# Two transformer layers with three-part attention scores: each query or key projection leaves PSUM once, in fp32, and VectorE makes its first bf16 part

## The diff under test

For each of a projection's two banks ACT wrote the first bf16 part and the fp32 copy, both from PSUM. Now ACT writes only the fp32 copy, and DVE casts the first part from it in SBUF before it subtracts. A semaphore orders cast and subtraction, and the durations of `QK` on ACT and `SPLIT` on DVE in the model are set anew, so that the list of pieces is laid out with other numbers.

```diff
-ON_ACT = {"S": 0.98, "FLIP": 0.58, "TR": 1.55, "QK": 2.76, "FC1": 1.9, "OUT": 0.6, "TABLE": 1.3}
-ON_DVE = {"F": 0.63, "V": 0.69, ..., "LN": 2.3, "SPLIT": 2.2}
+ON_ACT = {"S": 0.98, "FLIP": 0.58, "TR": 1.55, "QK": 1.38, "FC1": 1.9, "OUT": 0.6, "TABLE": 1.3}
+ON_DVE = {"F": 0.63, "V": 0.69, ..., "LN": 2.3, "SPLIT": 2.9}
...
-        s_r1, s_p2, s_p3 = sem("rest_done"), sem("part2_done"), sem("part3_done")
+        s_p1, s_r1, s_p2, s_p3 = sem("part1_done"), sem("rest_done"), sem("part2_done"), sem("part3_done")
...
                                 eng.wait_ge(s_, count)
-                            eng.activation(parts[:, i % N_PARTS, 0, 0:nt], ps[:, sbank(n) + c, 0:nt], ACT.Identity,
-                                           bias=cols[:, col + c:col + c + 1])
                             last = eng.activation(rest(i)[:, 0:nt], ps[:, sbank(n) + c, 0:nt], ACT.Identity,
                                                   bias=cols[:, col + c:col + c + 1])
                         last.then_inc(s_sfree, 1)
...
                     eng.wait_ge(s_sfree, s_no["QK", a, which, b] + 1)
                     for i in (job, job + 1):
+                        eng.tensor_copy(parts[:, i % N_PARTS, 0, 0:nt], rest(i)[:, 0:nt]).then_inc(s_p1, 1)
+                    for i in (job, job + 1):
+                        eng.wait_ge(s_p1, i + 1)
                         eng.tensor_tensor(rest(i)[:, 0:nt], rest(i)[:, 0:nt], parts[:, i % N_PARTS, 0, 0:nt], ALU.subtract)\
                             .then_inc(s_r1, 1)
```

More of the change, by code:

```diff
@@ L88 @@
          "MG": 1.74}
-ON_ACT = {"S": 0.98, "FLIP": 0.58, "TR": 1.55, "QK": 2.76, "FC1": 1.9, "OUT": 0.6, "TABLE": 1.3}
-ON_DVE = {"F": 0.63, "V": 0.69, "OP": 0.69, "FC2": 0.42, "MV": 0.4, "MG": 1.4, "MAX": 0.25, "INVERT": 0.25, "LN": 2.3, "SPLIT": 2.2}
+ON_ACT = {"S": 0.98, "FLIP": 0.58, "TR": 1.55, "QK": 1.38, "FC1": 1.9, "OUT": 0.6, "TABLE": 1.3}
+ON_DVE = {"F": 0.63, "V": 0.69, "OP": 0.69, "FC2": 0.42, "MV": 0.4, "MG": 1.4, "MAX": 0.25, "INVERT": 0.25, "LN": 2.3, "SPLIT": 2.9}
 ON_POOL = {"LN": 6.3, "MAX": 1.6, "SPLIT": 2.4, "DIVIDE": 1.3, "PRE": 2.4}
```

## The program it belongs to

```python
# layer 1
h = layernorm(x, ln1_g, ln1_b)
q, k, v = split(h @ in_proj_w.T + in_proj_b, 3)
x = x + attend(q, k, v) @ out_proj_w.T + out_proj_b
q = layernorm(x, ln2_g, ln2_b) @ cq_w.T + cq_b
k, v = ctx @ ck_w.T + ck_b, ctx @ cv_w.T + cv_b
x = x + attend(q, k, v) @ co_w.T + co_b
x = x + gelu(layernorm(x, ln3_g, ln3_b) @ ff1_w.T + ff1_b) @ ff2_w.T + ff2_b
# layer 2: x0, x1 are the halves of x; shifts, scales and gates come from the first two context rows
x_i = x_i + gate * mha(modulate(ln(x_i)))                    # self-attention in each half
x_0, x_1 = x_0 + gate * mha_cross(x_0, x_1), x_1 + gate * mha_cross(x_1, x_0)
x_i = x_i + gate * mlp(modulate(ln(x_i)))

def attend(q, k, v):            # 16 heads of 16
    return softmax(q @ k.T / 4) @ v
```

## Where the time went without the edit

| what | before |
|---|---|
| median of three runs | 2796.93 us |
| profiled execution, its own time | 2792.2 us |
| span of the profile | 2790.4 us |
| PE busy | 2629.9 us (94%) |
| DVE busy | 2004.3 us (72%) |
| ACT busy | 1692.1 us (61%) |
| POOL busy | 388.0 us (14%) |
| granted TensorE clock, mean | 0.98 |

### Profiler output for the unedited kernel

The page is one execution under the profiler, slowest core; times in us unless marked ns, Lnnn a source line. Parts: engine busy times, 40 slices in busy tenths (PEclk is TensorE's granted clock), DMA queues, the critical chain, the costliest instruction groups (busy, mean ns, idle before and its releaser), DMA issues. The chain is left out here.

```text
span 2790.4 us, 38418 instructions
## 1 busy us (share of the span) xinstructions
PE 2629.9 (94%) x14012; PEld 990.2 (35%) x14012; DVE 2004.3 (72%) x3485; ACT 1692.1 (61%) x1905; POOL 388.0 (14%) x578
## 2 busy tenths in 40 slices
PE   4799999999999999999999999999999999999995
PEld 2423232232232232353353343443333333444344
DVE  3697788888888778857857766767778778675821
ACT  2045666666666666666666666666666656666661
POOL 2200101010010010011202111212121121101201
PEclk9789999999999999999999999999999999999998
DMA  4511311112112122112212112222222222111100
GB/s 139 156 40 33 112 47 50 53 42 57 51 40 60 44 55 63 44 38 61 48 30 63 46 34 69 54 79 70 68 70 59 73 62 68 52 46 50 36 16 12
DMA packets 192506, 159.94 MB, mean 57 GB/s; under 512 B 55744, under 2 KB 181184, under 8 KB 192320
## 3 DMA queue, kind: packets, MB, share of 16 engines
q1 hardware_dynamic: 189456, 153.57, 20.2%
q10 hardware_dynamic: 2864, 3.93, 0.4%
HBM read 120.57 MB, written 27.10 MB: 53 GB/s over the span
## 5 line engine op out<-in xcount | busy, mean ns | idle before, releaser
L993 DVE TENSOR_REDUCE mx<-ps 128x1 f32<-128x512 f32 (+1 forms) x2880 | 1793.7, 678 | 454.8 <-PE ps L765 449.6
L915 ACT ACTIVATE E<-ps 128x1024 f32<-128x1024 f32 (+1 forms) x1440 | 1424.9, 1024 | 727.0 <-PE ps L751 707.7
L765 PE MATMUL ps<-K,Q 96*128 96x512 bf16 (+1 forms) x3072 | 942.8, 370 | 14.9 <-DVE mx L993 9.6
L751 PE MATMUL ps<-Q,K 99*128 99x512 bf16 (+1 forms) x2880 | 866.5, 383 | 38.7 <-ACT hid L959 25.1
L784 PE MATMUL ps<-E,V 128*17 128x512 f32 (+1 forms) x5760 | 761.6, 601 | 34.1 <-ACT E L915 29.5
L765 PEld LDWEIGHTS ps<-K,Q 96*128 96x128 bf16 x3072 | 285.1, 97 | 639.8 <-DVE mx L993 333.3
L751 PEld LDWEIGHTS ps<-Q,K 99*128 99x128 bf16 (+1 forms) x2880 | 236.6, 98 | 655.1 <-ACT E L915 360.7
L784 PEld LDWEIGHTS ps<-E,V 128*17 128x17 f32 (+1 forms) x5760 | 96.1, 95 | 269.0 <-ACT E L915 181.2
L1167 POOL CAST mp<-nm 128x16 bf16<-128x16 f32 x64 | 16.3, 255 | 1090.7 <-DVE nm L1000 1090.7
L957 ACT ACTIVATE parts<-ps,cols 128x512 bf16<-128x512 f32 (+1 forms) x64 | 43.3, 676 | 164.9 <-PE ps L816 161.3
L1186 POOL TENSOR_TENSOR parts<-hid,parts 128x512 bf16<-128x512 f32 (+1 forms) x64 | 74.4, 1182 | 368.1 <-DVE parts L1041 368.1
(11 more groups left out here) (81 smaller groups left out, 1041.1 us busy)
## 6 DMA issues: line engine op xcount, KB each, us to landing
K<-k_parts SPq DMA_DIRECT2D x1056, 64.0 KB, 2.2
Q<-q_parts SPq DMA_DIRECT2D x384, 64.0 KB, 2.3
q_parts<-parts SPq DMA_DIRECT2D x32, 384.0 KB, 2.9
k_parts<-parts SPq DMA_DIRECT2D x30, 384.0 KB, 2.9
aT<-O SPq DMA_DIRECT2D x256, 32.0 KB
inverse<-inverses SPq DMA_DIRECT2D x64, 128.0 KB
xs<-in_x SPq DMA_DIRECT2D x4, 512.0 KB, 11.7
ff<-in_ff SPq DMA_DIRECT2D x2, 1024.0 KB, 7.0
```

The source lines that it names most:

```text
L751: last = eng.matmul(ps[0:u.KW[s], sbank(n) + i, :], K[0:KQ + KM, slot, hd, at:at + u.KW[s]], Q[0:KQ + KM, v % N_QUERIES, hd, :], start=Tru ...
L765: last = eng.matmul(ps[:, rbank(n), i * u.KBW[kb]:(i + 1) * u.KBW[kb]], Q[0:KQ, v % N_QUERIES, hd, qt * P:(qt + 1) * P], K[0:KQ, qn % N_QU ...
L915: eng.activation(E[0:u.KW[s], gs % N_EXP, 2 * p:2 * p + 2, :], ps[0:u.KW[s], sbank(n):sbank(n) + 2, :], ACT.Exp, scale=SCALE).then_inc(s_s ...
L993: eng.tensor_reduce(to, of, AX.X, ALU.max).then_inc(s_rfree, 1)
```

## Measured

Faster: a run takes 0.57% less time than it did.

The changed kernel takes 2779.41 us (median of four runs, 2776.94 to 2782.45) where the kernel before, run beside it, takes 2795.66 us: 16.3 us less, a ratio of 0.9943 with a 95% interval of 0.9926 to 0.9960. Measured a second time, beside other runs of before, it took 2779.9 us against 2794.3 us, a ratio of 0.9951 (0.9936 to 0.9966). The profiled execution took 2782.45 us, the slowest of its four, and its span is 2780.6 us.

What follows compares the result with a forecast made beforehand. PE, busy 94% of the span, was taken to bound the kernel. At most 22 us off its waits for ACT, half of it coming back, left 11 us: 2796.9 - 11 = 2786 us, range 2768 to 2804 us.

Steps and rivals of the forecast that it cites:

- PE waiting for ACT: After projections, PE waits for ACT's last copy pass 16 times, 25.1 us in all, a mean of 1.57 us.
- the banks that ACT empties: After a projection, the next scores but one need the bank pair that ACT empties in four passes, about 2.75 us.
- the exponentials that ACT owes: While emptying a projection's banks, ACT also owes the exponentials of the scores before; no separate size given.
- 1.38 us from each wait: At PE's waits after projections, two fewer ACT passes of 0.69 us remove at most 1.38 us of a mean 1.57.
- 22 us as its bound: Over PE's 16 waits for ACT's copy, at most 16 x 1.38 = 22 us gained; other projections counted as nothing.
- The half that was to come back: PE, going on sooner, meets the next exponential or reduction sooner; half of 22 us returns as waits, leaving 11 us.
- DVE has room: DVE, 72% busy, can take two more casts per projection, 0.84 us each time and 27 us in all.
- row maxima queue behind the casts: On DVE, row-maximum reductions queue behind the added casts and the search banks they free come later; no separate size.
- cost or give some microseconds anywhere: Changed model durations lay out a new order over the whole kernel, shifting time either way by some microseconds; widens the range.
- The way to 2805 us: Worse-placed scores and searches, with 27 us on DVE delaying reductions, make PE lose overall: about 2805 us; chance of slower 0.18.

## Looking back

### Why the prediction was right, and where its sum was off

**The number.** The prediction was 2786 us, 11 us less than the 2796.9 us of before. The changed kernel took 2779.4 us, 16.3 us less than the kernel before beside it, and 14.4 us less when both were measured again. The cause was foreseen; that the size came this near is in part luck, since the sum had one term too large and left out two that the runs show: a new wait in the new order, and PE's clock.

**The cause.** The main cause of the 16 us is that ACT makes two passes less after each projection and so reaches the next exponentials sooner, which PE needs next. The changed instructions in the old order took 2777.9 us against 2793.4 us for the kernel before (0.9946, 0.9929 to 0.9962), and PE's waits for ACT's copy of a projection fell from 25.1 to 7.5 us there. The new order without the changed instructions took 2801.0 us, 7.6 us more than before.

**Which path it was.** The prediction named PE waiting for ACT, and that held: PE's busy time over the whole span hardly changed (2629.9 us before, 2629.4 and 2624.4 us in two profiles after). It spoke of the banks that ACT empties and, beside them, of the exponentials that ACT owes. The second is what pays. With the banks released as early, but ACT still making four passes, the kernel took 2791.9 us, 0.9994 of before: PE's waits for the banks fell by 17.6 us and its waits for exponentials rose by 16.7 us. Early banks alone are thus worth nothing here; ACT's time ahead of the exponentials is what counts.

**The size of a pass.** The prediction took 1.38 us from each wait, twice a pass of 0.69 us, and had 22 us as its bound. This term was too large: passes in a row start 0.58 us apart (2285.99, 2286.57, 2287.14 and 2287.72 in one projection before), so they overlap by about 0.11 us, and two passes less free ACT 1.16 us sooner. Sixteen waits then give 18.6 us. The wait shown in the timeline fell from 1.65 to 0.49 us, by just 1.16; all of them together fell by 17.6 us. The Trainium skill's page "ScalarE: Activation LUTs", section "What ACT_TABLE_LOAD costs", says that back-to-back activations overlap by about 93 ns; the trace agrees, with about 110 ns between start steps and durations.

**The half that was to come back.** The prediction took half off, 11 us, because PE would meet the next exponential or reduction sooner. As a size of PE's idle time that was near: of the 17.6 us of waits for the copy, 8.3 and 9.0 us came back in the two profiles that were taken of the changed kernel, and PE's idle time over the whole span fell from 160.5 to 151.2 and 151.9 us. But it came back elsewhere. ACT moves the accumulator of each of the 64 attention units out of PSUM once. From the first such move to the last, PE's waits for exponentials stayed about as they were (26.1 and 27.5 us between 230 and 2700 us, for 25.9 before), and those for row maxima too; instead one wait of 4.7 us (5.9 in the second profile) appeared, where ACT can move an accumulator only once a DMA has read the one before. It is there with the new order alone too (4.8 us), and not with the changed instructions in the old order. Another 2.9 us came back in the opening, ahead of the first move.

**What the sum left out.** The rest of the gain is PE's busy time, for which the prediction had no term. From the first move to the last the same 13280 matmuls were busy for 2433.7 us before and for 2425.6 and 2426.3 us after; with the changed instructions in the old order it was 2428.7 us. Part of this is the granted clock: five of PE's waits for ACT's copy before were each soon followed by a fall to half, as the last section shows, and after only one place has such a fall. What the rest is stays open. In the opening the same 581 matmuls went the other way, 157.6 us before and 165.2 and 159.8 us after.

**What the opening lost.** Until the first accumulator is moved, the changed kernel takes 10.5 and 5.0 us longer in its two profiles than the kernel before in its one. In both, 2.9 us of this are idle time of PE (59.7 to 62.6 us); the other 7.6 and 2.2 us are busy time of the same matmuls, at a mean granted clock of 0.81 and 0.83, for 0.84 before. The idle time comes about like this. Early on POOL fills a part of K with ones for 13.75 us, and a cast on DVE that meets this ends only when it ends. Before, that cast was DVE's last step of a split; now it is the first, and two subtractions and two casts still stand between it and the value additions for which PE waits. In the kernel after (timeline of 64 to 90 us, all engines):

```profile
70.07 13.75 POOL L1115 MEMSET K<- 3x16384 bf16 x1
71.03 13.40 DVE L1035 CAST parts<-hid 128x512 bf16<-128x512 f32 x2 [2.70 <-ACT hid L957]
84.35 1.28 DVE L1038 TENSOR_TENSOR hid<-hid,parts 128x512 f32<-128x512 f32 x2
85.56 0.75 DVE L1042 CAST parts<-hid 128x512 bf16<-128x512 f32 x2
...
86.23 1.87 DVE L1052 TENSOR_TENSOR V<-ps,rows 128x512 f32<-128x512 f32 x3
...
87.05 3.32 PE L833 MATMUL ps<-wq,V 128*128 128x256 f32 x7 [14.27 <-DVE V L1052]
```

Subtractions and second casts take 84.35 to 86.31, 2.0 us; PE's wait was 11.2 us before, 13.4 us with the changed instructions in the old order, and 14.3 us here. Whether the change has any part in the lower clock is not settled: two executions of the very same kernel differ by 5.4 us in this opening, all of it busy time, and with the old order of the opening put back the kernel took 2778.0 us, not clearly less than 2779.9.

**DVE's casts.** The prediction said that DVE has room, but that row maxima queue behind the casts. In the old order this shows, as 8.7 us more of PE's waits for row maxima between 230 and 2700 us; the new order puts them back to 0.6 us. The prediction put no price on this. With the new cast made twice, 27 us more for DVE, the kernel took 2787.5 us, 7.6 more than the changed kernel. Its profile has 6.7 to 7.4 us more of PE's idle time, 5.5 of them in the opening.

**The new order.** It was to cost or give some microseconds anywhere. Alone it cost 7.6 us. In its profile PE is idle for 1.9 us more in the opening and 5.9 us more behind it, 4.8 of these in the one wait for the move of an accumulator. With the changed instructions the total was about the same with it (2779.4 and 2779.9 us) as without it (2777.9 us). The way to 2805 us, a worse order with DVE in the way, did not come about, though the order alone went to 2801 us.

### What to carry to other kernels

An engine that looks idle by its share can still be worth shortening at one spot: look for the work that stands ahead of what the bottleneck needs next, and count its waits there. Releasing a buffer earlier does not help when the same engine must deliver the next result anyway; it is that engine's time that has to shrink. Price a row of like instructions by the distance of their starts, not by their durations, and when a model orders the work, test the new order and the new instructions apart. When two profiles differ, split the difference into idle and busy time of the bottleneck, stretch by stretch, with the granted clock beside it: it shows what a total of waits, or one start time, does not.

### What the runs showed of the hardware

A cast from fp32 to bf16 on DVE, SBUF to SBUF, takes 0.42 us, but one that started while POOL's 13.75 us memset of K ran (70.07 to 83.82) lasted 13.07 us, until that memset was done. In the kernel before, two tensor-tensor subtractions of the same size (a bf16 tile from an fp32 one, both in SBUF) ran during the same memset in 1.29 us, at their usual 0.69 us each, and the cast behind them lasted 11.28 us. So in these rows the form of the instruction decides. The timeline of the kernel before:

```profile
66.79 13.75 POOL L1114 MEMSET K<- 3x16384 bf16 x1
68.33 1.29 DVE L1037 TENSOR_TENSOR hid<-hid,parts 128x512 f32<-128x512 f32 x2 [2.04 <-ACT hid L959]
69.54 11.61 DVE L1041 CAST parts<-hid 128x512 bf16<-128x512 f32 x2
```

The Trainium skill's page "SBUF — State Buffer", section "Who interferes with whom", has the rule: VectorE in a 2-port mode, which casts can enter, and GpSimd block each other for a whole instruction, while an operation with two SBUF inputs contends only with a GpSimd instruction that reads SBUF. Both halves agree with these rows: the cast stood still beside the memset, and the subtractions did not. No row here shows in which mode the cast ran.

PE's waits can cost more than their own length. In the kernel before, between the first and last move of an accumulator, the granted clock fell from 1.00 to 0.50 (2.4 to 1.2 GHz) at five places, and at each PE had just stood still for 1.65 us until ACT's copy ended. At the late projection, in the windows and PE's timeline of before:

```profile
2289.20:2292.40 3.20, 3.20 (x13) 0.46 (x12) 2.41 (x5) 1.04 (x2) 2.24 (x2) 0.50 0.11 40
...
2289.70 1.91 PE L784 MATMUL ps<-E,V 128*17 128x512 f32 x8
```

In the kernel after, PE stood still for 0.49 us at this projection, the clock stayed at 1.00 (2281.0 to 2284.2 us), and the same eight matmuls took 1.05 us:

```profile
2281.36 1.05 PE L784 MATMUL ps<-E,V 128*17 128x512 f32 x8
```

The other four places of before, each at 0.50 as well, begin at 1043, 1286, 1883 and 1961 us. After, the one fall is behind the wait of 4.74 us at 1939 us. The other waits of before for ACT's copy, 11 of the 16, were followed by no fall.
